# The last layer norm of a graph network, moved from its own stage into the third attention

## The chip, the cores and the metric

One core of a Trainium2 chip. The metric is the time on the device for one execution of the whole program, in microseconds (us); of several runs the median is taken.

## The reference, cut to what matters

The network runs four graph layers over 3125 nodes of 256 features and 50000 edges; each is followed by a residual and a layer norm. The part that the change touches is the end of the fourth layer, whose second attention (`_gat_layer`) is the third attention of this kind in the kernel if one counts by its loops (two attentions stand ahead of it), and the norm behind it:

```python
def _layernorm(x, axis=-1, eps=1e-05):
    m = jnp.mean(x, axis=axis, keepdims=True)
    v = jnp.var(x, axis=axis, keepdims=True)
    return (x - m) / jnp.sqrt(v + eps)

def _gat_layer(x, src, dst, n, W, a_src, a_dst, b):
    h = x @ W
    e = leaky_relu((h @ a_src)[src] + (h @ a_dst)[dst], 0.2)
    ex = jnp.exp(e - segment_max(e, dst)[dst])
    alpha = ex / segment_sum(ex, dst)[dst]
    return segment_sum(h[src] * alpha[:, None], dst) + b

h = relu(_gat_layer(x, src, dst, W1, ...))
h = relu(_gat_layer(h, src, dst, W2, ...))
x = _layernorm(x + h)          # the output
```

## The kernel before, in words

The nodes are cut into 25 blocks (`NB`) of 125 rows (`P`); `xs` holds all of them in on-chip memory, 125 partitions x 25 blocks x 256. An attention (`stage_attention`) treats the edges as a dense 3125 x 3125 matrix of counts. Its outer loop runs over 5 groups (`NG`) of 5 destination blocks (`GB`); its inner loop over the 25 source blocks, called chunks, c = 0 to 24. For a chunk:

- ScalarE (ACT) computes two exponentials of 125 x 625 (lines 1261 and 1263), since the leaky slope makes two candidates.
- VectorE (DVE) takes the greater of the two for a pair of chunks (line 1346), then caps it and multiplies it by the counts, which gives `p`, one of four slots (line 1357). Between these it works ahead on the next group's running maximum over the masks (`greatest`, lines 1286 and 1289; spread over the chunks 0 to 18), so the last group has none of it.
- TensorE (PE) multiplies `p` by the features into PSUM, 5 destination blocks per chunk (line 1403).

The order on each engine is written out by hand, with semaphores between the engines. ACT may start an even chunk c when DVE has made the `p` of all chunks up to c - 3 (the wait on `s_p` ahead of line 1261); ACT's odd chunk has no wait of its own. DVE starts the maximum of the pair (c, c+1) when both pairs of exponentials are there (`s_e`). DVE's `p` waits for a free slot (`s_pv`). After chunk 18 the next group's maxima are complete: PE transposes them after its chunk 19 (`turn`, line 1385), DVE computes limits from them (lines 1299 to 1309), PE spreads these after its chunk 21 (`rows`, line 1393), ACT copies them (lines 1252 and 1253) and only then starts the next group's exponentials.

A finished group is closed within the next one: `take` (lines 1315 to 1323, at chunk 1) divides by the sum and adds the bias, `settle` (lines 1335 and 1337, one block each at chunks 2 to 6) adds the positive part to `xs` and takes `bn_stats`. For the last group both come at the end.

The last norm is a stage of its own, `stage_last`, in a new block of engine programs: DVE aggregates the statistics of all 25 blocks (line 950), ACT takes one root (line 1818), DVE inverts it (line 955) and normalises the 25 blocks in place (line 960), and SP's queue stores a group of five blocks (640000 bytes) each time a group is done (line 1832). ACT's function tables are loaded by the compiler where a function needs another set; the attention loads that of Exp at its start (line 1237), the root in `stage_last` another (line 1818).

Of the kernel before, what the change touches and what calls it, by code (L numbers as in the profile page):

```python
# [12 lines left out]
F32 = mybir.dt.float32  # L13
# [4 lines left out]
ALU = mybir.AluOpType  # L18
ACT = mybir.ActivationFunctionType
# [3 lines left out]
P = 125  # L23
NB = N // P
# [4 lines left out]
LN_EPS = 1e-5  # L29
SLOPE = 0.2  # L30
GB = 5
NG = NB // GB
# [17 lines left out]
def sem_of(nc, ctx):  # L50

    def sem(name):
        TAKEN.append(nc.alloc_semaphore(name))
        return TAKEN[-1]
    return sem
# [533 lines left out]
def groups_of(tile):  # L589

    return [tile[:, g * GB:(g + 1) * GB] for g in range(NG)]
# [43 lines left out]
def blk(t, b):  # L635

    if isinstance(b, int):
        return t[:, b, :]
    return t[:, bass.ds(b, 1), :].rearrange("p a n -> p (a n)")


def col(t, b):
    return t[:, b:b + 1] if isinstance(b, int) else t[:, bass.ds(b, 1)]
# [303 lines left out]
def norm_factors(dve, k, s_var, s_root):  # L947

    for b in range(NB):
        dve.bn_aggr(k.mv[:, b, :], k.stats[:, b, :])  # L950
    dve.drain()  # L951
    dve.tensor_scalar(k.rstd[:], k.mv[:, :, 1], LN_EPS, None, ALU.add).then_inc(s_var, 1)  # L952
    dve.tensor_copy(k.mean[:], k.mv[:, :, 0])
    dve.wait_ge(s_root, 1)
    dve.reciprocal(k.rstd[:], k.rstd[:])  # L955
    dve.drain()  # L956


def norm_block(dve, k, out, b):
    return dve.tensor_scalar(out, blk(k.xs, b), col(k.mean, b), col(k.rstd, b), ALU.subtract, ALU.mult)  # L960
# [191 lines left out]
                                                 ALU.mult, ALU.add).then_inc(s_lo, 1)  # L1152


def stage_attention(nc, k, name, mx, finish, bias=None):

# [9 lines left out]
    with ExitStack() as ctx:  # L1168
        sb0, sem0 = sb_of(nc, ctx), sem_of(nc, ctx)
        sb = lambda n, s, d: sb0(f"{name}_{n}", s, d)  # L1170
        sem = lambda n: sem0(f"{name}_{n}")
# [10 lines left out]
        p = sb("p", [P, P_SLOTS, GB, P], F32)  # L1182
# [3 lines left out]
            "w", "qmax", "tr", "rcol", "bc", "r", "e", "x", "p", "pv", "out", "set"))  # L1186
        s_relu = sem("relu")
        s_seen = sem("seen")

        def spread(r):  # L1190
            return (k.ps[0:P, 5 + 2 * r, 0:4 * P].rearrange("p (j n) -> p j n", j=4),
                    k.ps[0:P, 6, r * P:(r + 1) * P])
# [6 lines left out]
        def e_slot(g, c):  # L1199

            return (g * UNITS + c // 2) % E_SLOTS
# [16 lines left out]
        with nc.Block() as block:  # L1218
            @block.sync
            def _(sp):  # L1220
# [11 lines left out]
                    body(g, False)  # L1232
                body(NG - 2, True)

            @block.scalar
            def _(act):
                act.preload_act_table(ACT.Exp)

                def relus(g):

                    for j in range(GB):
                        act.wait_ge(s_out, g * GB + (j + 1))
                        act.sem_inc(s_seen, 1)
                        act.activation(blk(k.y, g * GB + j), t[:, j, :], ACT.Relu).then_inc(s_relu, 1)

                def body(g, first, last):
                    act.wait_ge(s_bc, g + 1)
                    if not first:
                        act.wait_ge(s_e, g * NB)
                    for r in range(2):  # L1250
                        many, one = spread(r)
                        act.copy(rrow[:, r, 0:4, :], many)
                        act.copy(rrow[:, r, 4, :], one)
                    act.drain().then_inc(s_r, 1)
                    for c in range(NB):
                        u = g * UNITS + c // 2
                        if c % 2 == 0 and u >= E_SLOTS:
                            behind = 2 * E_SLOTS if c else 2 * E_SLOTS - 1
                            act.wait_ge(s_p, g * NB + (c - behind + 2))
                        m = e_slot(g, c)  # L1260
                        act.activation(e[:, m, 0, c % 2, :], rrow[:, 0].rearrange("p j n -> p (j n)"), ACT.Exp,  # L1261
                                       bias=k.q[:, c:c + 1])
                        act.activation(e[:, m, 1, c % 2, :], rrow[:, 1].rearrange("p j n -> p (j n)"), ACT.Exp,  # L1263
                                       bias=k.q_slope[:, c:c + 1]).then_inc(s_e, 1)
                        if c == 3 and not first and finish == "relu":
                            relus(g - 1)

                if finish == "relu":
                    act.sem_inc(s_relu, GB)
                groups(body)  # L1270
                if finish == "relu":
                    relus(NG - 1)

            @block.vector
            def _(dve):
# [51 lines left out]
                def settle(g, j):  # L1327

                    b = g * GB + j
                    if j == 0:  # L1330
                        dve.drain()
                    if finish == "relu":
                        return
                    if finish == "both":
                        dve.scalar_tensor_tensor(blk(k.xs, b), t[:, j, :], 0.0, blk(k.xs, b), ALU.max, ALU.add)
                        dve.drain()
                    dve.bn_stats(blk(k.stats, b), blk(k.xs, b))

                def body(g, first, last):
                    for c in range(NB):  # L1340
                        m = e_slot(g, c)
                        if c % 2 == 0:
                            many = min(2, NB - c)
                            dve.wait_ge(s_e, g * NB + (c + many))
                            x = e[:, m, 0, 0:many, :]
                            dve.tensor_tensor(x, x, e[:, m, 1, 0:many, :], ALU.max).then_inc(s_x, 1)  # L1346
                        if not last:
                            for n in maxima(g, c):
                                greatest(g + 1, n)
                        if c % GB == 0:  # L1350
                            dve.wait_ge(s_cnt[c // GB], g * 16 + 16)
                        if c == 1 and not first:
                            take(g - 1)
                        if g * NB + c >= P_SLOTS:
                            dve.wait_ge(s_pv, g * NB + (c - P_SLOTS + 1))
                        dve.wait_ge(s_x, g * UNITS + (c // 2 + 1))
                        dve.scalar_tensor_tensor(p[:, p_slot(g, c)], e[:, m, 0, c % 2, :].rearrange("p (j n) -> p j n", j=GB), 1.0,  # L1357
                                                 chunk(counts, c), ALU.min, ALU.mult).then_inc(s_p, 1)
                        if 2 <= c < 2 + GB and not first:
                            settle(g - 1, c - 2)  # L1360
                        if c == AHEAD - 1 and not last:
                            dve.drain().then_inc(s_qmax, 1)
                        if c == AHEAD + 2 and not last:
                            limits(g + 1)
# [6 lines left out]
                take(NG - 1)  # L1371
                for j in range(GB):
                    settle(NG - 1, j)

            @block.tensor
            def _(pe):
# [428 lines left out]
                out(NB - 1)  # L1805


def stage_last(nc, k, out):

    with ExitStack() as ctx:  # L1810
        sem = sem_of(nc, ctx)
        s_var, s_root, s_norm, s_store = sem("o_var"), sem("o_root"), sem("o_norm"), sem("o_store")
        rows = out.rearrange("(b p) d -> p b d", p=P)
        with nc.Block() as block:
            @block.scalar
            def _(act):
                act.wait_ge(s_var, 1)
                act.activation(k.rstd[:], k.rstd[:], ACT.Sqrt).then_inc(s_root, 1)  # L1818

            @block.vector  # L1820
            def _(dve):
                norm_factors(dve, k, s_var, s_root)
                for n in range(NG):
                    for b in range(n * GB, (n + 1) * GB):
                        norm_block(dve, k, blk(k.xs, b), b)
                    dve.drain().then_inc(s_norm, 1)  # L1826

            @block.sync
            def _(sp):
                for n in range(NG):  # L1830
                    sp.wait_ge(s_norm, n + 1)
                    sp.dma_start(rows[:, n * GB:(n + 1) * GB], groups_of(k.xs)[n]).then_inc(s_store, 16)
                sp.wait_ge(s_store, 16 * NG)


def program(nc, ins, outs):
    TAKEN.clear()
    with ExitStack() as ctx:
        sb = sb_of(nc, ctx)
        k = Core()  # L1840
# [26 lines left out]
        first = ExitStack()  # L1867
# [12 lines left out]
        with ExitStack() as att:  # L1880
            k.h = sb_of(nc, att)("h_att", [P, NB, D + 1], F32)
            mx = Maxima(nc, att, "m1")
# [18 lines left out]
        with ExitStack() as att:  # L1901
            mx = Maxima(nc, att, "m3")
            stage_project(nc, k, "p3", mx, k.xs, True, p3)
            stage_attention(nc, k, "t3", mx, "relu", ins["L3_gnn_b1"])
        with ExitStack() as att:
            mx = Maxima(nc, att, "m4")
            stage_project(nc, k, "p4", mx, k.y, False, p4)
            stage_attention(nc, k, "t4", mx, "both", ins["L3_gnn_b2"])
        stage_last(nc, k, outs["out"])


# [27 lines left out]
```

## Time and profile before

| what | us |
|---|---|
| runs timed | 3234.80, 3235.48, 3235.17; median 3235.17 |
| the profiled execution | 3236.36 |
| its span, first to last instruction | 3234.7 |
| last matmul of the last attention | ends at 3189.66 of the span |
| the stage of the last norm and its stores | 3196.6 to 3234.7 of the span |

The profile is of one execution. Its span runs from the first to the last instruction, and the execution's own time is 1.66 us longer. Times in the rows are counted from the start of the span. PE is the matrix engine, PEld its weight load, DVE the vector engine, ACT the scalar engine, POOL GpSimd, SP the engine whose queue issues most transfers; "PEclk" is the clock that TensorE was granted, as a share of 2.4 GHz.

### The profile page before, as it was taken

Reading aid. Unit: us, or ns where it says so; the run is one execution under the profiler, and the core shown is the slowest. Engines: PE = TensorE matmul, PEld = TensorE weight load, DVE = VectorE, ACT = ScalarE, POOL = GpSimd, SP = SyncE. Lnnn points to the kernel's source line nnn. Section 1 sums busy time; section 2 is a strip of 40 time slices with the busy share of each in tenths; the row PEclk is TensorE's granted clock in tenths of the full one; section 3 lists DMA queues with packets and bytes.
Section 4 is the critical chain, followed back from the end, with each engine's and each line's share of the span. In section 5 each row is a group of like instructions: output and inputs, shape, how many; then the busy total and the mean of one; then the engine's idle time right before and its main releaser. Section 6 shows DMA issues by size and latency. Waiting matters only on the chain. (4 is left out here: it accounts for less than half of the span.)

```text
span 3234.7 us, 51863 instructions
## 1 busy us (share of the span) xinstructions
PE 2821.1 (87%) x13972; PEld 1940.0 (60%) x13973; DVE 2264.9 (70%) x4982; ACT 1419.5 (44%) x2839; POOL 79.4 (2%) x118
## 2 busy tenths in 40 slices
PE   4999999985999999688896979999977989878884
PEld 2544444442666666477784646676745777667673
DVE  5899999994223222789974447777758889588994
ACT  1455555552000100365552125666645566355552
POOL 0000010110000000000000001000000000000000
PEclk8999999997999999899998989999988999989997
DMA  2122333444333332433205521000033431333311
GB/s 69 51 91 91 112 122 120 130 150 147 120 113 128 121 111 94 150 113 117 90 26 171 170 68 20 0 0 0 0 107 106 127 110 50 124 116 110 99 50 40
DMA packets 195993, 302.02 MB, mean 93 GB/s; under 512 B 32997, under 2 KB 173332, under 8 KB 195892
## 3 DMA queue, kind: packets, MB, share of 16 engines
q1 hardware_dynamic: 184164, 254.31, 25.3%
q0 software_dynamic: 11728, 46.45, 4.0%
q8 instruction: 53, 0.87, 0.1%
q14 instruction: 48, 0.39, 0.0%
HBM read 252.71 MB, written 47.98 MB: 93 GB/s over the span
## 5 line engine op out<-in xcount | busy, mean ns | idle before, releaser
L1403 PE MATMUL ps<-h_att,t_p 125*125 125x257 f32 x3750 | 862.8, 389 | 93.5 <-DVE t_p L1357 63.4
L1403 PEld LDWEIGHTS ps<-h_att,t_p 125*125 125x125 f32 x3750 | 703.4, 191 | 245.4 <-DVE t_p L1357 105.3
L1261 ACT ACTIVATE t_e<-t_rrow,q 125x625 f32<-125x625 f32 x375 | 303.6, 810 | 282.7 <-DVE t_p L1357 279.7
L1357 DVE SCALAR_TENSOR_TENSOR t_p<-t_e,m_counts 125x625 f32<-125x625 f32 x375 | 299.1, 805 | 33.5 <-PE ps L1403 22.5
L1346 DVE TENSOR_TENSOR t_e<-t_e 125x1250 f32<-125x1250 f32 (+1 forms) x195 | 273.9, 1405 | 59.5 <-ACT t_e L1263 57.8
L829 PE MATMUL ps<-parts_a,a_ring 125*125 125x512 f16 x1250 | 281.1, 382 | 39.4 <-PEq L600 37.1
L1263 ACT ACTIVATE t_e<-t_rrow,q_slope 125x625 f32<-125x625 f32 x375 | 300.2, 801 | 0.0
L487 ACT ACTIVATE r_e<-ps 125x512 f32<-125x512 f32 x254 | 152.0, 598 | 325.7 <-PE ps L530 325.7
L425 DVE TENSOR_SCALAR marks<-t_iota,begin,key 125x1050 f16<-125x1050 uint16 x508 | 279.9, 551 | 0.1
L547 PE MATMUL ps<-r_e,dst_hot 125*42 125x257 f32 x1016 | 274.2, 392 | 0.0
L541 PE MATMUL ps<-marks,low_hot 125*128 125x504 f16 x1524 | 273.7, 314 | 0.0
L829 PEld LDWEIGHTS ps<-parts_a,a_ring 125*125 125x125 f16 x1250 | 171.7, 138 | 138.7 <-issue 43.1
L896 DVE TENSOR_TENSOR g_z<-ps,g_z_lo 125x256 f32<-125x256 f32 x75 | 31.8, 425 | 314.8 <-ACT g_z_lo L864 314.1
L1289 DVE SCALAR_TENSOR_TENSOR m_qmax<-m_masks,q,m_qmax 125x625 f32<-125x625 bf16 x288 | 249.3, 866 | 4.0 <-DVE m_qmax L1289 0.5
L864 ACT ACTIVATE g_z_lo<-ps 125x256 f32<-125x256 f32 x75 | 28.7, 383 | 468.7 <-PE ps L831 468.7
L529 PE MATMUL ps<-w_hi_e,f_hilo 128*125 128x256 f16 x508 | 132.7, 286 | 77.5 <-DVE f_hilo L402 72.9
L541 PEld LDWEIGHTS ps<-marks,low_hot 125*128 125x128 f16 x1524 | 131.0, 98 | 97.4 <-issue 3.2
L529 PEld LDWEIGHTS ps<-w_hi_e,f_hilo 128*125 128x125 f16 x508 | 69.4, 137 | 191.8 <-issue 148.4
L424 DVE TENSOR_SCALAR low_hot<-lo_iota,low 125x128 f16<-125x128 f16 x508 | 129.1, 254 | 60.1 <-PE ps L541 38.2
L547 PEld LDWEIGHTS ps<-r_e,dst_hot 125*42 125x42 f32 x1016 | 100.7, 119 | 110.4 <-issue 61.5
L1551 PE MATMUL ps<-mw_hi,m_ut_hi 128*125 128x512 f16 x400 | 154.7, 387 | 13.1 <-ACT m_ut_hi L1631 12.9
L829 PE MATMUL ps<-parts_c,a_ring 125*125 125x512 f16 x625 | 142.1, 385 | 26.0 <-PEq L1120 26.0
(247 smaller groups left out, 4108.7 us busy)
## 6 DMA issues: line engine op xcount, KB each, us to landing
a_ring<-a_dram SPq DMA_DIRECT2D x100, 781.2 KB, 4.3
m_masks<-m_dram SPq DMA_DIRECT2D x75, 781.2 KB, 5.9
m_counts<-a_dram SPq DMA_DIRECT2D x75, 781.2 KB, 4.5
ea<-in_eaT SPq DMA_DIRECT2D x255, 125.0 KB, 2.1
a_dram<-a_out POOLq DMA_DIRECT2D x25, 781.2 KB, 3.9
m_dram<-m_out POOLq DMA_DIRECT2D x25, 781.2 KB, 3.9
gi_staged<-in_L_gnn_w SPq DMA_DIRECT2D x10, 512.0 KB, 5.9
xs<-in_x POOLq DMA_DIRECT2D x1, 3125.0 KB, 35.2
```

The costliest lines, as they stand in the source:

```text
L425: dve.tensor_scalar(marks[:, i], k.t_iota[:].rearrange("p c w -> p (c w)"), begin, key[:, tile[i]], ALU.add, ALU.is_equal).then_inc(s_mark ...
L529: pe.matmul(mlp[:, i], f_hilo[:, i, :], w_hi[:], start=True, stop=False, skip_group_check=True)
L541: mm = pe.matmul(k.ps[:, 3 * h + m, 0:(end - c) * W], low_hot[:, i, :], marks[:, i, c * W:end * W], start=(first and i == 0 and m < 2), st ...
L547: mm = pe.matmul(esum(h), dst_hot[:, i, :], r[:, i, :], start=False, stop=False, skip_group_check=True)
L829: pe.matmul(k.ps[0:P, bank, :], a_ring[0:P, i, c * P:(c + 1) * P], parts[:, c, :], start=(c == 0), stop=False)
L1261: act.activation(e[:, m, 0, c % 2, :], rrow[:, 0].rearrange("p j n -> p (j n)"), ACT.Exp, bias=k.q[:, c:c + 1])
L1263: act.activation(e[:, m, 1, c % 2, :], rrow[:, 1].rearrange("p j n -> p (j n)"), ACT.Exp, bias=k.q_slope[:, c:c + 1]).then_inc(s_e, 1)
L1289: dve.scalar_tensor_tensor(qmax[:], chunk(masks, c), k.q[:, c:c + 1], qmax[:], ALU.add, ALU.max).then_inc(s_max, 1)
L1346: dve.tensor_tensor(x, x, e[:, m, 1, 0:many, :], ALU.max).then_inc(s_x, 1)
L1357: dve.scalar_tensor_tensor(p[:, p_slot(g, c)], e[:, m, 0, c % 2, :].rearrange("p (j n) -> p j n", j=GB), 1.0, chunk(counts, c), ALU.min, A ...
L1403: mm = pe.matmul(k.ps[0:P, j, 0:D + 1], p[:, p_slot(g, c), j, :], k.h[:, c, :], start=(c == 0), stop=(c == NB - 1))
L1551: pe.matmul(ps_m[1][:, n, :], ut_hi[:, 0, c, :], part_w[:, c, n * 512:(n + 1) * 512], start=(c == 0 and part_w is w2_hi), stop=False, skip ...
```

## The change

The norm goes into the attention for this one call. One group late, in chunk 7, DVE aggregates the five blocks' statistics (`variances`); in chunk 12 ACT takes their root (`roots`); in chunk 16 DVE inverts it and makes the shift (`factors`); in chunk 18 ACT normalises the five blocks in place (`normalise`), and POOL's queue stores each block (128000 bytes) as it is done. For the last group all of it comes at the end. `stage_last` is gone.

```diff
-def stage_attention(nc, k, name, mx, finish, bias=None):
+def stage_attention(nc, k, name, mx, finish, bias=None, out=None):
...
+        if out is not None:
+            shift = sb("shift", [P, NB], F32)
+            s_var, s_root, s_shift, s_norm, s_store = (sem(v) for v in ("var", "root", "shift", "norm", "store"))
+            out_rows = out.rearrange("(b p) d -> p b d", p=P)
...
+            if out is not None:
+                @block.gpsimd
+                def _(pool):
+                    for b in range(NB):
+                        pool.wait_ge(s_norm, b + 1)
+                        pool.dma_start(out_rows[:, b], k.xs[:, b]).then_inc(s_store, 16)
+                    pool.wait_ge(s_store, 16 * NB)
...
+                def roots(g):
+                    of = slice(g * GB, (g + 1) * GB)
+                    act.wait_ge(s_var, g + 1)
+                    act.activation(k.rstd[:, of], k.rstd[:, of], ACT.Sqrt).then_inc(s_root, 1)
+
+                def normalise(g):
+                    act.wait_ge(s_shift, g + 1)
+                    for b in range(g * GB, (g + 1) * GB):
+                        act.activation(k.xs[:, b, :], k.xs[:, b, :], ACT.Identity, bias=shift[:, b:b + 1],
+                                       scale=k.rstd[:, b:b + 1]).then_inc(s_norm, 1)
...
                         if c == 3 and not first and finish == "relu":
                             relus(g - 1)
+                        if c == 12 and not first and out is not None:
+                            roots(g - 1)
+                        if c == 18 and not first and out is not None:
+                            normalise(g - 1)
...
+                if out is not None:
+                    roots(NG - 1)
+                    normalise(NG - 1)
...
+                def variances(g):
+                    of = slice(g * GB, (g + 1) * GB)
+                    dve.drain()
+                    for b in range(g * GB, (g + 1) * GB):
+                        dve.bn_aggr(k.mv[:, b, :], k.stats[:, b, :])
+                    dve.drain()
+                    dve.tensor_scalar(k.rstd[:, of], k.mv[:, of, 1], LN_EPS, None, ALU.add).then_inc(s_var, 1)
+
+                def factors(g):
+                    of = slice(g * GB, (g + 1) * GB)
+                    dve.wait_ge(s_root, g + 1)
+                    dve.reciprocal(k.rstd[:, of], k.rstd[:, of])
+                    dve.drain()
+                    dve.scalar_tensor_tensor(shift[:, of], k.mv[:, of, 0], -1.0, k.rstd[:, of], ALU.mult,
+                                             ALU.mult).then_inc(s_shift, 1)
...
                         if 2 <= c < 2 + GB and not first:
                             settle(g - 1, c - 2)
+                        if c == 7 and not first and out is not None:
+                            variances(g - 1)
+                        if c == 16 and not first and out is not None:
+                            factors(g - 1)
...
                 for j in range(GB):
                     settle(NG - 1, j)
+                if out is not None:
+                    variances(NG - 1)
+                    factors(NG - 1)
...
-def stage_last(nc, k, out):
...
-            stage_attention(nc, k, "t4", mx, "both", ins["L3_gnn_b2"])
-        stage_last(nc, k, outs["out"])
+            stage_attention(nc, k, "t4", mx, "both", ins["L3_gnn_b2"], outs["out"])
```

## Rows read from the trace of the kernel before

**Rows 1.** The page's part 1: busy time and share of the span by engine.

```profile
PE 2821.1 (87%) x13972; PEld 1940.0 (60%) x13973; DVE 2264.9 (70%) x4982; ACT 1419.5 (44%) x2839; POOL 79.4 (2%) x118
```

**Rows 2.** Timeline of the end: start us, us, engine, line, operation [idle before <-releaser].

```profile
3189.69 0.17 DVE L1315 TENSOR_SCALAR t_den<-ps 125x5 f32<-125x5 f32 x1 [7.86 <-PE ps L1403]
...
3196.15 0.43 DVE L1337 BATCH_NORM_STATS2 stats<-xs 125x6 f32<-125x256 f32 x1
3196.85 1.28 ACT L1818 ACT_TABLE_LOAD   x1 [19.96 <-PEq L1218]
3196.88 1.76 DVE L950 BATCH_NORM_AGGREGATE mv<-stats 125x2 f32<-125x6 f32 x25 [0.30 <-PEq L1218]
3198.72 0.18 DVE L952 TENSOR_SCALAR rstd<-mv 125x25 f32<-125x25 f32 x1
...
3198.93 0.23 ACT L1818 ACTIVATE rstd<-rstd 125x25 f32<-125x25 f32 x1 [0.80 <-DVE rstd L952]
3199.19 0.32 DVE L955 RECIPROCAL rstd<-rstd 125x25 f32<-125x25 f32 x1 [0.21 <-ACT rstd L1818]
3199.58 9.01 DVE L960 TENSOR_SCALAR xs<-xs,mean,rstd 125x256 f32<-125x256 f32 x25
3201.34 21.62 SPq L1832 DMA_DIRECT2D out_x<-xs  x5
```

**Rows 3.** Waits of SP's queue at the end: waited for, us in total, times, longest.

```profile
SPq L1814 <- DMA out_x<-xs: 11.4, 1, 11.4
```

**Rows 4.** Timeline of the last attention's group 3, chunks 7 to 24, cut.

```profile
3091.44 0.82 ACT L1261 ACTIVATE t_e<-t_rrow,q 125x625 f32<-125x625 f32 x1 [2.34 <-DVE t_p L1357]
...
3095.69 1.46 DVE L1346 TENSOR_TENSOR t_e<-t_e 125x1250 f32<-125x1250 f32 x1
...
3107.15 0.80 ACT L1263 ACTIVATE t_e<-t_rrow,q_slope 125x625 f32<-125x625 f32 x1
...
3108.47 0.81 DVE L1357 SCALAR_TENSOR_TENSOR t_p<-t_e,m_counts 125x625 f32<-125x625 f32 x1
3109.19 0.87 DVE L1289 SCALAR_TENSOR_TENSOR m_qmax<-m_masks,q,m_qmax 125x625 f32<-125x625 bf16 x1
...
3110.69 1.46 DVE L1346 TENSOR_TENSOR t_e<-t_e 125x1250 f32<-125x1250 f32 x1
...
3114.61 4.60 PE L1403 MATMUL ps<-h_att,t_p 125*125 125x257 f32 x20 [0.68 <-DVE t_p L1357]
...
3126.30 0.57 ACT L1252 COPY t_rrow<-ps 125x500 f32<-125x500 f32 x1 [6.14 <-PE ps L1393]
...
3127.40 0.30 ACT L1253 COPY t_rrow<-ps 125x125 f32<-125x125 f32 x1
3127.80 0.82 ACT L1261 ACTIVATE t_e<-t_rrow,q 125x625 f32<-125x625 f32 x1
```

**Rows 5.** Timeline of ACT in an earlier projection: a normalisation by Identity and its follower.

```profile
2445.01 0.60 ACT L1027 ACTIVATE xs<-xs,p_shift,rstd  x1
2445.51 0.78 ACT L1033 COPY h_att<-ps 125x256 f32 x2
```

**Rows 6.** Timeline of the last group, 4: PE's last stretch, and DVE's chunks 12, 13.

```profile
3143.55 46.11 PE L1403 MATMUL ps<-h_att,t_p 125*125 125x257 f32 x210 [0.24 <-DVE t_p L1357]
...
3157.29 1.53 DVE L1357 SCALAR_TENSOR_TENSOR t_p<-t_e,m_counts 125x625 f32<-125x625 f32 x2
```

**Rows 7.** Timeline of PE behind two changes of group, both after 2.77 us idle.

```profile
2922.81 9.40 PE L1403 MATMUL ps<-h_att,t_p 125*125 125x257 f32 x33 [2.77 <-DVE t_t L1323]
...
3064.75 4.62 PE L1403 MATMUL ps<-h_att,t_p 125*125 125x257 f32 x20 [2.77 <-DVE t_t L1323]
```

**Rows 8.** Windows around these two: us, engines busy (xcount), PEclk, DMA share, GB/s.

```profile
2920.00:2930.00 10.00, 7.22 (x27) 5.96 (x27) 9.63 (x18) 3.76 (x6) 0.00 (x0) 0.83 0.00 0
...
3061.00:3071.00 10.00, 6.79 (x31) 5.14 (x30) 9.67 (x18) 4.70 (x7) 0.00 (x0) 1.00 0.00 0
```

**Rows 9.** POOL's stores in an early stage: KB each, median us from issue to landing.

```profile
e_dram<-e_out POOLq DMA_DIRECT2D x2, 84.3 KB, 3.8
```

More of the change, by code:

```diff
@@ L1805, in _ @@
                 out(NB - 1)
-def stage_last(nc, k, out):
[L1810 to L1833, printed above, removed]
 def program(nc, ins, outs):
```

## The prediction

> **What bounds the kernel now.** The page comes first: PE is busy 87% of the span and DVE 70% [rows 1], but both are means over stages, and this change lives in two places only: the end, and groups 1 to 4 of the last attention. So the timeline of the end is read next, then that of one group. In the end [rows 2] the reader sees that the last matmul releases DVE at 3189.69, that DVE closes the last group until 3196.6 (3196.15 + 0.43), and that the stage of the norm then takes DVE until 3208.6 (3199.58 + 9.01). The span ends at 3234.7. What ends it is the stores: SP issues five from 3201.34, is done issuing at 3222.96, and waits 11.4 more [rows 3], until 3234.36. PE does nothing for the last 45.0 us. Within a group [rows 4] the reader sees another limit: while DVE still has the next group's maxima to make, chunks 0 to 18, PE and ACT both wait for its `p`, so what holds DVE up holds all up. From chunk 18 on PE has no gap of note up to the next group's rows, and ACT's copy waits 6.14 us for them.
>
> **The end: what is removed and added.** Closing the group stays as it is, to 3196.6. Then only five blocks are left. Aggregating: 1.76 us for 25 [rows 2] is 0.07 each, 0.36 for five, with a drain before and the sum with its drain after (0.3) 0.67. Root 0.23 and 0.03 for the signal; its table load falls into ACT's idle time behind the last exponential, since the load at 3196.85 ran ahead of the wait that held the root until 3198.93 [rows 2]. Inverting and shift, with signals, 0.5 at most (the inversion of all 25 took 0.32). ACT begins to normalise at 3198.1. An Identity of this shape takes 0.60 and lets the next one start after 0.50 [rows 5], so the first block is done at 3198.7, the fifth at 3200.7.
>
> Stores: before, 25 blocks took 33.0 us, 3201.34 to 3234.36 [rows 2, 3]. A small store by POOL lands 3.8 us after its issue [rows 9]; with that for the first block, the other 24 take 29.2, 1.22 each. Five blocks then need 3.8 + 4 x 1.22 = 8.7 from 3198.7 on: 3207.4, and the span ends 0.34 later as now, at 3207.7. That is **27.0 us less**. The ends: if the five land side by side, the last lands 3.8 after 3200.7, 30 less; if they start only when all are there and take a fifth of the 33.0 besides the 3.8, 23.4 less. I take the middle because both rows are stores of about this size.
>
> **Inside groups 1 to 3: what is added,** told on group 3 of [rows 4]; the order of work is the same in all three.
> - Chunk 7: `variances` stands in DVE's queue with the next pair's maximum behind it, and DVE has no idle time: **0.67**, in full.
> - Chunk 12: ACT starts this chunk's exponentials at 3091.44 and ends them at 3092.96 (0.82, the second 0.80 and 0.72 later). Now two table loads and the root come ahead of chunk 13: 1.28 + 0.23 + 1.28, some 0.05 for starts. Chunk 13 takes 1.52 more: 3097.32. DVE wanted the pair at 3095.69 [rows 4]: **1.67** late. ACT's slack there is only 1.3 us.
> - Chunks 16 to 18: `factors` follows the `p` of 3108.47, at 3109.19; it holds DVE 0.37 and its shift is out at 3109.68. ACT, done with chunk 18's exponentials at 3107.95 (3107.15 + 0.80), now waits 1.7 us on it, with the normalisation and chunk 19's exponentials queued behind. Five blocks at 0.50 [rows 5], then 1.52: 3113.74 with the signal. DVE wanted the pair (18, 19) at 3110.69: **3.05** late, the 0.37 included. DVE's own new wait, for the root, costs nothing, as the root is done in chunk 12.
>
> That is 5.39 a group and **16.2** for three. It is not given back: PE's idle time before chunk 18, 0.68 now, grows to 3.7, and from there to ACT's copy at 3126.30 PE, DVE's limits and PE's rows follow one another, and the next group hangs on them. The ends: DVE's own 1.04 a group, 3.1 in all, if ACT's additions were hidden; the upper end is the dearer table switch below.
>
> **Group 4** has no maxima and PE sets the pace: 210 records of 21 chunks in 46.11 us [rows 6], 2.2 a chunk, chunk 12 due at 3161.1. Its `p` is ready at 3158.1 [rows 6], 3.0 ahead. It comes later by 0.67 and by the whole of ACT's addition, some 2.85, as there is no slack: **0.5** late. At chunk 18 PE's queue of four `p` covers ACT's halt to 0.1. Without this cover group 4 would cost 5 us as the others do.
>
> **PE's clock.** In the nine changes of group with 2.77 us of idle PE in the three attentions, the clock fell to 1.2 GHz behind seven; two kept 2.4 GHz, one of each stands in [rows 7]. Where it fell, the mean granted clock of 10 us is 0.83, else 1.00 [rows 8]: 1.7 us of full-clock time are lost. There they cost nothing, because DVE is the limit. The new idle time at chunk 18 is longer, 3.7, and PE is the limit behind it. Three groups x 1.7 x 7/9 is **4.0**; the ends are 0 and 5.1. The shorter new gap at chunk 12 lies where PE has slack, and I put it at nothing.
>
> POOL has nothing else to do in this stage, and its 25 issues have nobody behind them but the end; the early stores, 0.64 MB a group of some 70 us, run beside loads that SP asks for a group ahead. Both at nothing; SP's queue loses its five stores.
>
> **Sum:** -27.0 + 16.2 + 0.5 + 4.0 = -6.3. The profiled execution took 3236.36, 1.66 more than its span and 1.19 more than the median, 3235.17; so 3230.1 by its own time, **3229.0** by the median.
>
> A table switch is taken as its load, 1.28 [rows 2]; a drain of ACT costs 0.10 (3127.40 + 0.30 to 3127.80 in [rows 4]). No row has a load right behind running exponentials. The Trainium skill (ScalarE: Activation LUTs, section What ACT_TABLE_LOAD costs) counts a drain of about 1.38 us beside the load, 2.66 a switch, and its section Table sets: the hidden batching unit advises to batch by set, which speaks against this change; by that figure the eight switches inside would add an estimated 11 us and the time would be about 3240.
>
> **Rivals.**
> - *A dearer table switch; slower.* Each switch stops ACT between running exponentials, so it may cost more than the load alone. Were it two loads' time, 2.56, the chunk 12 halts would grow by 2.56 in groups 1 to 3 and about 2.5 in group 4, 10.2 in all: 3239. It turns the sign from 0.78 us more per switch (6.3 / 8). Against it: the drain of 0.10 [rows 4]. The page just named has the same mechanism. Chance 0.14.
> - *The clock holds.* Then 4.0 less: 3225. For it: two of nine gaps. Against it: the gap is longer than those. With it goes that the five last stores land side by side, 3 less. Chance 0.18.
> - *The stores are still the end.* If POOL's early stores were not done by the last group, 33 us of stores would stay and only the 16.2 + 0.5 + 4.0 be paid, at most 3255. Against it: 8.7 us of stores in a group of 70. With it I count whatever else holds DVE up from POOL. Chance 0.06.
>
> **How the numbers follow.** 0.2% of 3235 is 6.5 us, about what a measurement of this kernel can tell from no change; so faster begins below 3228.7 and slower above 3241.6. The forecast has 0.62 and lies on that edge: by its own bounds (stores and clock, 3226 to 3232) I count 0.25 of it as faster, 0.37 as the same. The clock's rival is faster, 0.18. The switch's is the same in 0.08, slower in 0.06; the last is the same in 0.03 and slower in 0.03. Faster 0.43, same 0.48, slower 0.09. The range goes from 3222 (clock held, stores side by side: 3229 - 4 - 3) to 3237, short of the full switch price.
>
> **What would show it.** From last matmul to the end of the span: 18 us instead of 45. In groups 1 to 3: two loads of 1.28 on ACT in chunk 12 and the pair's maximum about 1.7 late; at chunk 18 DVE idle about 2.7 on ACT, PE idle 3.7, and a granted clock under 1.00 behind it. From one group's `take` to the next, 5.4 more, or 7 where the clock falls. PE in group 4 nearly without a gap. The prediction is wrong if loads leave more than 0.1 around them, if the gap at chunk 18 leaves the clock at 2.4 GHz, or if the last stores take other than 8.7.

## The result, and the profile after

The changed kernel takes 3228.32 us (median; 3225.53 to 3233.12) against 3235.48 for the kernel before, timed beside it. The ratio is 0.9978, with a 95% interval of 0.9971 to 0.9986: 7.2 us less, 4.5 to 9.4 by the interval. The profiled execution took 3226.28, its span is 3224.7. On the page ACT and POOL have gained instructions, DVE has lost some [rows 1]:

```profile
PE 2824.5 (88%) x13972; PEld 1944.4 (60%) x13973; DVE 2257.3 (70%) x4969; ACT 1442.9 (45%) x2876; POOL 92.8 (3%) x143
```

That says little of the time. Two views do. The first is the timeline of the end, which answers to [rows 2] (start us, us, engine, line, operation, idle before and releaser):

```profile
3208.46 0.16 DVE L1347 TENSOR_SCALAR t_den<-ps 125x5 f32<-125x5 f32 x1 [7.22 <-PE ps L1460]
...
3214.92 0.43 DVE L1369 BATCH_NORM_STATS2 stats<-xs 125x6 f32<-125x256 f32 x1
3215.42 0.44 DVE L1376 BATCH_NORM_AGGREGATE mv<-stats 125x2 f32<-125x6 f32 x5
3215.94 0.17 DVE L1378 TENSOR_SCALAR rstd<-mv 125x5 f32<-125x5 f32 x1
3216.15 0.21 ACT L1262 ACTIVATE rstd<-rstd 125x5 f32<-125x5 f32 x1 [16.75 <-DVE rstd L1378]
...
3216.85 2.56 ACT L1268 ACTIVATE xs<-xs,t_shift,rstd 125x256 f32<-125x256 f32 x5 [0.50 <-DVE t_shift L1386]
3217.74 2.61 POOL L1244 DMA_DIRECT2D out_x<-xs  x5 [27.84 <-ACT xs L1268]
```

From DVE's `take`, released by the last matmul, to the end of the span are 16.2 us (3208.46 to 3224.7) instead of 45.0: **28.8 less**. DVE's closing of the group (3208.46 to 3215.35) is what it was; behind it come 1.5 us of factors, 2.56 of normalising on ACT, and five stores.

The second is the row of `take` in each group, which marks one round of the outer loop (same columns):

```profile
2918.53 0.15 DVE L1347 TENSOR_SCALAR t_den<-ps 125x5 f32<-125x5 f32 x1
...
2996.20 0.16 DVE L1347 TENSOR_SCALAR t_den<-ps 125x5 f32<-125x5 f32 x1
...
3074.09 0.16 DVE L1347 TENSOR_SCALAR t_den<-ps 125x5 f32<-125x5 f32 x1
...
3151.00 0.16 DVE L1347 TENSOR_SCALAR t_den<-ps 125x5 f32<-125x5 f32 x1
```

With the 3208.46 above the rounds take 77.67, 77.89, 76.91 and 57.46 us. The same rows of the kernel before stand at 2921.68, 2992.46, 3063.61, 3133.09 and 3189.69 (the last is in [rows 2]): 70.78, 71.15, 69.48 and 56.60. So the groups take 6.89, 6.74, 7.43 and 0.86 more, **21.9** in all. 28.8 less and 21.9 more is 6.9 less. The other 3.15 by which the two spans differ lie ahead of the first `take`, in code that is the same in both; that part differs from execution to execution by as much (in the runs below the first `take` stands between 2918.2 and 2926.9).

Group 3, the stretch of [rows 4], shows where a round's 7.4 went. The pair (8, 9), behind chunk 7, stood here before:

```profile
3086.04 1.46 DVE L1346 TENSOR_TENSOR t_e<-t_e 125x1250 f32<-125x1250 f32 x1
```

and after, with the chunks 12 and 18 behind it:

```profile
3097.63 1.45 DVE L1396 TENSOR_TENSOR t_e<-t_e 125x1250 f32<-125x1250 f32 x1
...
3103.75 0.80 ACT L1288 ACTIVATE t_e<-t_rrow,q_slope 125x625 f32<-125x625 f32 x1
...
3104.57 1.28 ACT L1262 ACT_TABLE_LOAD   x1
3105.86 0.21 ACT L1262 ACTIVATE rstd<-rstd 125x5 f32<-125x5 f32 x1
3106.09 1.28 ACT L1286 ACT_TABLE_LOAD   x1
3107.38 0.82 ACT L1286 ACTIVATE t_e<-t_rrow,q 125x625 f32<-125x625 f32 x1
...
3108.94 1.46 DVE L1396 TENSOR_TENSOR t_e<-t_e 125x1250 f32<-125x1250 f32 x1 [1.57 <-ACT t_e L1288]
...
3122.90 2.57 ACT L1268 ACTIVATE xs<-xs,t_shift,rstd 125x256 f32<-125x256 f32 x5 [1.69 <-DVE t_shift L1386]
...
3126.91 1.46 DVE L1396 TENSOR_TENSOR t_e<-t_e 125x1250 f32<-125x1250 f32 x1 [2.55 <-ACT t_e L1288]
...
3130.83 6.29 PE L1460 MATMUL ps<-h_att,t_p 125*125 125x257 f32 x20 [3.66 <-DVE t_p L1407]
```

The reader sees two halts of DVE on ACT, 1.57 where ACT changes its function table twice around the root (chunk 12), 2.55 where ACT has first waited 1.69 for DVE's shift and then normalised five blocks (chunk 18). Each delays DVE by 0.1 more than the wait shown, since an instruction that waits for nothing starts a little before the one ahead of it ends (3108.47 + 0.81 and 3109.19 in [rows 4]). So the delay is read from the maxima themselves, counted from `take` in each trace: the pair (8, 9) comes 23.54 behind it instead of 22.43, (12, 13) 34.85 instead of 32.08, (18, 19) 52.82 instead of 47.08. That is 1.11 by the variances of chunk 7, 1.66 by chunk 12 and 2.97 by the chunks 16 to 18; the 1.69 that are left of the round's 7.43 come after. Behind the second halt, PE has been idle for 3.66 us and its next twenty matmuls take 6.29, against 0.68 and 4.60 before [rows 4]. The windows behind the three chunks 18 show why (us, busy and count of PE, PEld, DVE, ACT, POOL; granted clock; DMA share; GB/s):

```profile
2974.00:2984.00 10.00, 9.07 (x38) 7.74 (x39) 6.59 (x14) 4.46 (x6) 0.00 (x0) 0.83 0.48 160
3052.00:3062.00 10.00, 9.40 (x38) 7.94 (x39) 6.37 (x13) 4.46 (x6) 0.00 (x0) 0.83 0.50 162
3129.00:3139.00 10.00, 8.17 (x32) 6.88 (x33) 6.61 (x11) 5.16 (x7) 0.00 (x0) 0.83 0.27 82
```

The clock, 0.83 on the mean of ten us, was at 1.2 GHz for a part of each.

### The profile page after: what moved, and what is told of

The parts are those of the page before. It is cut to its first block and busy times, and to the rows that moved or that the text cites. A ratio compares the mean times of both kernels' runs of the same rounds, so it can differ in the third digit from the quotient of the medians.

```text
span 3224.7 us, 51904 instructions
## 1 busy us (share of the span) xinstructions
PE 2824.5 (88%) x13972; PEld 1944.4 (60%) x13973; DVE 2257.3 (70%) x4969; ACT 1442.9 (45%) x2876; POOL 92.8 (3%) x143
## 5 line engine op out<-in xcount | busy, mean ns | idle before, releaser
L1407 DVE SCALAR_TENSOR_TENSOR t_p<-t_e,m_counts 125x625 f32<-125x625 f32 x375 | 298.5, 804 | 27.8 <-PE ps L1460 16.5
```

## The experiments

Every kernel was timed beside the kernel before on the same chip; the ratio is to that. "Rounds" are the times from `take` to `take`, as above.

**Are POOL's stores free inside the groups?** Only the last group is normalised; the other twenty blocks are stored as DVE leaves them.

```diff
-                        pool.wait_ge(s_norm, b + 1)
+                        if b < NB - GB:
+                            pool.wait_ge(s_raw, b + 1)
+                        else:
+                            pool.wait_ge(s_norm, b - (NB - GB) + 1)
...
-                        if c == 12 and not first and out is not None:
-                            roots(g - 1)
-                        if c == 18 and not first and out is not None:
-                            normalise(g - 1)
...
-                            variances(g - 1)
-                        if c == 16 and not first and out is not None:
-                            factors(g - 1)
+                            dve.drain().then_inc(s_raw, GB)
```

> Groups 0 to 3 are stored as they stand after their statistics, without root, factors and normalisation (this part of the output is left out); only group 4 is normalised. POOL's early stores stay, started from DVE in chunk 7. If the sum is made of a saved end and of costs that the norm's work has inside groups 1 to 3, this run has the saved end alone: PE's last matmul to the end of the span 16.3 us, from one take to the next 70.8, 71.2, 69.5 as before the change, and 28 to 29 us less than before, about 3207. Rival, the stores themselves cost inside the groups (POOL's issues or its transfers beside DVE and the loads): then the groups stay longer than before by 1 to 3 us each and the time is 3210 to 3216.

Measured: ratio 0.9907 (0.9892 to 0.9922), 3208.81 us against 3239.59. Rounds 71.03, 71.04, 69.70, 56.60, end 16.2. The rounds are within 0.3 of those before, with four groups' stores among them: the stores cost nothing there, and the end is not held by earlier stores. The 0.2 more in groups 1 and 3 stand behind chunk 7, where this run has its drain. All of the 21.9 is the work on ACT and DVE and what follows from it.

**What is the table switch worth?** In groups 0 to 3 the root is replaced by a copy that needs no other table, so these blocks are divided by the variance itself.

```diff
-                    act.activation(k.rstd[:, of], k.rstd[:, of], ACT.Sqrt).then_inc(s_root, 1)
+                    act.activation(k.rstd[:, of], k.rstd[:, of], ACT.Sqrt if g == NG - 1 else ACT.Identity).then_inc(s_root, 1)
```

> In groups 1 to 4 the root of chunk 12 is computed by Identity, which needs no other table (so the normalisation of groups 0 to 3 is by the variance, not its root). If the two loads of 1.28 make the wait of chunk 12, DVE's 1.58 us on ACT there goes to nothing in groups 1 to 3, the same in group 4 is worth 0.5 to 0.9, and with the lower clock that follows that gap the time is 5 to 8 us under the changed kernel's 3228.3, 3220 to 3223. If the switch costs nothing beyond what PE's clock and the wait of chunk 18 take anyway, 3226 to 3229.

Measured: ratio 0.9964 (0.9950 to 0.9977), 3226.17 us. Rounds 76.23, 76.24, 76.20, 57.11: 4.1 us less than the changed kernel's. DVE's waits for ACT's exponentials in this stretch:

```profile
DVE t_e L1396 <- ACT t_e L1288: 20.3, 6, 4.2
```

Six waits of 20.3 us: three of 4.2 at the start of a group, as before, and three of some 2.55 at chunk 18. The three at chunk 12 are gone, 5.0 us of delay, and group 4 takes 0.35 less. That makes 5.3, of which 4.1 came. Groups 1 and 2 gained 1.44 and 1.65, group 3 only 0.71, and the window behind its chunk 18 shows why:

```profile
3125.00:3135.00 10.00, 7.67 (x26) 6.29 (x27) 5.95 (x7) 5.66 (x8) 0.00 (x0) 0.66 0.29 82
```

There the clock stayed at 1.2 GHz for twice as long as in the changed kernel.

**What is the normalisation in chunk 18 worth?** Root and factors stay, the twenty blocks are not normalised.

```diff
-                        pool.wait_ge(s_norm, b + 1)
+                        if b < NB - GB:
+                            pool.wait_ge(s_raw, b + 1)
+                        else:
+                            pool.wait_ge(s_norm, b - (NB - GB) + 1)
...
-                        if c == 18 and not first and out is not None:
-                            normalise(g - 1)
...
+                            dve.drain().then_inc(s_raw, GB)
```

> Everything stays but the five normalisations on ACT in chunk 18 of groups 1 to 4 (groups 0 to 3 are stored unnormalised; this part is left out). Theory: DVE's 2.55 us on ACT at chunk 18 goes, 0.35 for the factors stays; three groups give 7.7, and PE's gap of 3.0 to 3.7 shrinks to about 1, so the granted clock stays at 1.00 behind it, 1.7 each, 5 more: 12 to 13 under 3228.3, about 3216. If the clock behind the gap costs nothing: about 3220.5.

Measured: ratio 0.9943 (0.9929 to 0.9956), 3222.42 us. Rounds 73.83, 73.82, 72.69, 57.82: 11.8 us less in all. The waits and the window behind group 3's chunk 18:

```profile
DVE t_e L1398 <- ACT t_e L1292: 17.4, 6, 4.2
```

```profile
3120.00:3130.00 10.00, 9.62 (x45) 8.02 (x44) 9.67 (x14) 6.10 (x9) 0.00 (x0) 1.00 0.17 63
```

The three waits of 2.55 are gone (7.65), and with them PE's gap and the fall of the clock. The 4.1 that the waits do not explain would be the clock's price, less what this run's extra drain costs (group 4 takes 0.36 more than in the changed kernel); the next run measures the clock alone.

**What is the clock worth?** PE multiplies something into an unused part of PSUM ahead of its chunks 12 and 18 in groups 1 to 3. The halts of DVE stay as they are.

```diff
+                        if out is not None and not first and not last:
+                            for _ in range({12: 4, 18: 6}.get(c, 0)):
+                                pe.matmul(k.ps[0:P, 6, 256:512], k.ident[0:P, 0:P], k.h[:, c, 0:D], start=True,
+                                          stop=True, skip_group_check=True)
```

> The changed kernel with four matmuls of 125 x 256 ahead of PE's chunk 12 and six ahead of its chunk 18 in groups 1 to 3, into a part of PSUM that nobody reads: some 1.7 and 2.6 us of work in gaps of 2.3 and 3.0 to 3.7. Nothing else changes. If the lower clock behind these gaps costs 1.7 us each, as I put it for chunk 18, the granted clock stays at 1.00 there and three groups give 4 to 5.5: 3223 to 3224.5. If the clock is without effect on the time, 3228; if the added matmuls hold up the products, above 3228.

Measured: ratio 0.9962 (0.9948 to 0.9975), 3227.25 us. Rounds 76.22, 76.23, 75.24, 57.47: 1.45, 1.66 and 1.67 less than the changed kernel's, 0 in group 4. The timeline at group 3's chunk 18, and the windows behind the three:

```profile
3131.17 2.76 PE L1458 MATMUL ps<-h_att,ident 125*125 125x256 f32 x12
...
3134.99 4.60 PE L1464 MATMUL ps<-h_att,t_p 125*125 125x257 f32 x20 [1.07 <-DVE t_p L1407]
```

```profile
2978.00:2988.00 10.00, 8.93 (x44) 7.50 (x43) 8.17 (x10) 7.53 (x11) 0.00 (x0) 1.00 0.44 135
3055.00:3065.00 10.00, 8.92 (x44) 7.47 (x44) 8.26 (x12) 6.76 (x10) 0.00 (x0) 1.00 0.46 148
3131.00:3141.00 10.00, 8.93 (x44) 7.50 (x43) 8.38 (x10) 7.32 (x11) 0.00 (x0) 1.00 0.33 101
```

Twenty matmuls take 4.60 again. The clock's price in the changed kernel is **4.8 us**, and with the clock held the three rounds are 5.44, 5.08 and 5.76 above those before, 16.3.

In the changed kernel the clock also fell behind two of the three chunks 12 (0.83 in the windows from 2955 and 3034, 1.00 in that from 3112), and the fillers ahead of chunk 12 held it there (1.00). This cost nothing. In group 1 the maximum of the pair (18, 19), in the changed kernel, is this row:

```profile
2971.01 1.46 DVE L1396 TENSOR_TENSOR t_e<-t_e 125x1250 f32<-125x1250 f32 x1 [2.55 <-ACT t_e L1288]
```

and in this run, behind its `take`:

```profile
2925.78 0.16 DVE L1347 TENSOR_SCALAR t_den<-ps 125x5 f32<-125x5 f32 x1
...
2978.27 1.46 DVE L1396 TENSOR_TENSOR t_e<-t_e 125x1250 f32<-125x1250 f32 x1 [2.55 <-ACT t_e L1288]
```

From `take` these are 52.48 (from 2918.53) and 52.49; in group 2 they are 52.47 and 52.50. So the whole 4.8 belongs to the three falls behind chunk 18, 1.6 each.

**The changed kernel again,** beside the next three on their chip.

> The changed kernel as it is, beside the others on their chip: ratio to the kernel before 0.997 to 0.999 as measured, take to take about 77.7, 77.9, 76.9 and 57.5 us, with the granted clock under 1.00 behind chunk 18 of each of groups 1 to 3.

Measured: ratio 0.9982 (0.9973 to 0.9991), 3230.80 us against 3237.07. Rounds 77.65, 77.91, 76.93, 57.47, each within 0.03 of those above.

**A root in ACT's idle time.** The root goes behind chunk 24's exponentials, where ACT waits for the next group's rows, and the table of the exponentials is loaded back at once; the factors go to chunk 8 of the next group, and the blocks are normalised one at a time in chunks 9 to 17.

```diff
-                        if c == 12 and not first and out is not None:
-                            roots(g - 1)
-                        if c == 18 and not first and out is not None:
-                            normalise(g - 1)
+                        if c in (9, 11, 13, 15, 17) and g >= 2 and out is not None:
+                            normalise(g - 2, (c - 9) // 2)
+                    if not first and out is not None:
+                        roots(g - 1)
+                        if not last:
+                            act.preload_act_table(ACT.Exp)
+                        else:
+                            for j in range(GB):
+                                normalise(g - 1, j)
...
-                        if c == 16 and not first and out is not None:
-                            factors(g - 1)
+                        if c == 8 and g >= 2 and out is not None:
+                            factors(g - 2)
...
```

> The same norm with ACT's part moved: the root of group g-1 comes behind chunk 24 of group g, where ACT waits some 6 us for PE's rows (the table of Exp is loaded back there too), factors in chunk 8 of the group after, and one block is normalised in each of the chunks 9, 11, 13, 15, 17 of it; group 3's comes behind chunk 24 of the last group. Theory: only DVE's 0.77 and 0.35 a group stay, each block's 0.50 fits in ACT's idle time of 1.3 us a pair, no gap of PE grows, the clock has no new fall: 4 us inside in place of 22, so 17 to 19 under the changed kernel, about 3210. Rival, the normalisation is dear wherever it stands (0.50 a block on ACT shows in full, or the table comes back late at the change of group by 1 to 3 us): 3214 to 3222.

Measured: ratio 0.9933 (0.9920 to 0.9947), 3214.03 us. Rounds 71.58, 73.10, 71.76, 59.13, end 16.2. The loads cost nothing in the idle time: group 1, which has nothing to normalise yet, takes 0.80 more than before, the price of the variances in chunk 7. But groups 2 to 4 take 1.95, 2.28 and 2.53 more. Two rows of the timeline, of groups 2 and 4:

```profile
3018.79 0.60 ACT L1268 ACTIVATE xs<-xs,t_shift,rstd 125x256 f32<-125x256 f32 x1 [7.98 <-DVE t_shift L1392]
...
3160.95 1.46 DVE L1402 TENSOR_TENSOR t_e<-t_e 125x1250 f32<-125x1250 f32 x1 [2.75 <-ACT t_e L1288]
```

ACT reaches chunk 9 early and then waits 7.98 us for factors that DVE makes in its own chunk 8. With the wait in its queue ACT loses its lead, and DVE waits for it afterwards. Counted from `take`, group 2's pair (8, 9), behind the variances, comes 0.77 later than before, and the pair (10, 11), behind the factors, 2.29. The misplaced steps were the variances and, above all, the factors.

**SP's queue for the last five stores.**

```diff
+                if out is not None:
+                    for b in range(NB - GB, NB):
+                        sp.wait_ge(s_norm, b + 1)
+                        sp.dma_start(out_rows[:, b], k.xs[:, b]).then_inc(s_last, 16)
+                    sp.wait_ge(s_last, 16 * GB)
...
-                    for b in range(NB):
+                    for b in range(NB - GB):
```

> The changed kernel with the last group's five stores issued by SP's queue, block by block, the earlier ones by POOL as before. POOL's five are all moved 1.9 us behind the last issue, but the span ends 3.1 us after the last byte, where SP's end came 0.34 us behind its last landing. If the queue's end is POOL's own cost, SP saves up to 2.7 but moves 640000 bytes at 112 GB/s, 5.7 us, in place of 2.7: 3227 to 3230. If the rate belongs to the size of the store and not to the queue: 3225.5. If the end belongs to the program: 3231.

Measured: ratio 0.9980 (0.9970 to 0.9989), 3230.75 us; end 16.8. No difference from the 3230.80 beside it. SP's wait at the end (its issues start at 3220.98, the span ends at 3228.7):

```profile
SPq L1223 <- DMA out_x<-xs: 5.1, 1, 5.1
```

SP's stores move at some 110 GB/s and the span ends 0.4 after the last of them. POOL's, below, move twice as fast, and the span ends later behind them: the two differences nearly cancel.

**Both edits together:** the diff of the idle root and that of SP's last stores.

> ACT's part as in the run with the root in the idle time, and the last group's stores by SP's queue. The two edits touch different stretches, so their differences should add: 3209 to 3212 where the idle root gives 3210 and SP's stores are neutral.

Measured: ratio 0.9939 (0.9925 to 0.9952), 3216.13 us; rounds 71.57, 73.09, 71.77, 59.12, end 16.5. As the idle root alone.

**All in idle places.** As the idle root, but the variances go to chunk 20, where DVE has no more maxima to make, the factors behind chunk 24, and in the last group the blocks are normalised in chunks 13 to 21.

```diff
-                        if c in (9, 11, 13, 15, 17) and g >= 2 and out is not None:
-                            normalise(g - 2, (c - 9) // 2)
+                        at = 13 if last else 9
+                        if c in range(at, at + 2 * GB, 2) and g >= 2 and out is not None:
+                            normalise(g - 2, (c - at) // 2)
...
-                        if c == 7 and not first and out is not None:
+                        if c == 20 and not first and out is not None:
                             variances(g - 1)
...
-                        if c == 8 and g >= 2 and out is not None:
-                            factors(g - 2)
...
+                    if not first and out is not None:
+                        factors(g - 1)
```

> The run with the root in ACT's idle time left 1.1 to 2.8 us of DVE waiting on ACT in groups 2 to 4, because ACT stood 5.5 to 8.0 us before the factors of DVE's chunk 8 and had lost its lead. Now all of DVE's part lies where DVE waits as well: variances in chunk 20, ahead of the 1.2 us in which DVE waits for PE's transposes, factors behind chunk 24, in the 4.2 us in which it waits for the next group's exponentials; the blocks are normalised in chunks 9 to 17 as before, in the last group in 13 to 21. If only the places made the cost, take to take is within 0.5 of 70.8, 71.2, 69.5 and 56.6, the tail stays 16.2, and the time is 27 to 29 under the kernel before, ratio 0.991. If ACT's 0.50 a block costs by itself, 2.5 a group more, ratio 0.993 to 0.994.

Measured: ratio 0.9908 (0.9891 to 0.9924), 3205.11 us against 3235.32. The rows of `take`, and where the root stands in group 2:

```profile
2918.97 0.15 DVE L1354 TENSOR_SCALAR t_den<-ps 125x5 f32<-125x5 f32 x1
...
2989.75 0.16 DVE L1354 TENSOR_SCALAR t_den<-ps 125x5 f32<-125x5 f32 x1
...
3047.11 1.28 ACT L1262 ACT_TABLE_LOAD   x1
...
3048.63 1.28 ACT L1298 ACT_TABLE_LOAD   x1
...
3052.43 0.57 ACT L1277 COPY t_rrow<-ps 125x500 f32<-125x500 f32 x1 [2.52 <-PE ps L1457]
...
3060.54 0.15 DVE L1354 TENSOR_SCALAR t_den<-ps 125x5 f32<-125x5 f32 x1
...
3129.99 0.15 DVE L1354 TENSOR_SCALAR t_den<-ps 125x5 f32<-125x5 f32 x1
...
3186.59 0.17 DVE L1354 TENSOR_SCALAR t_den<-ps 125x5 f32<-125x5 f32 x1 [7.52 <-PE ps L1467]
```

Rounds 70.78, 70.79, 69.45, 56.60: the same as before the change to 0.4, and end 16.3. The run moves three things at once and does not part them. Both table loads are done 2.5 us before ACT's copy gets its rows. The whole norm costs no more inside than leaving it out did in the first run, and the kernel is some 30 us faster than the one before and 23 faster than the changed one.

## Why the prediction was right, and where it was off

The forecast was 6.3 less, the result 7.2 less. The sign and the mechanisms inside the groups held; the step of the last stores was wrong by the prediction's own last sign, as they took other than 8.7. That the total is so near is in part luck: the end saved 1.8 more than forecast, and group 4 and the clock cost 1.2 more.

- **The end: 27.0 forecast, 28.8 measured.** The stores were mis-sized. From the first block done to the end of the span the working had 8.7 + 0.34; it is 7.3 (the first of five at 3216.85 + 0.6 to 3224.7). The trace of after gives 2.3 from issue to landing (DMA issues of the last five: KB each, median us), not the 3.8 taken from [rows 9]:

```profile
out_x<-xs POOLq DMA_DIRECT2D x5, 125.0 KB, 2.3
```

  The issues, not the transfers, are spaced: 0.52 each. The windows of the last microseconds show the transfers side by side, at over 200 GB/s, and a last one in which nothing moves though the span has not ended:

```profile
3219.00:3220.00 1.00, 0.00 (x0) 0.00 (x0) 0.00 (x0) 0.41 (x1) 1.00 (x3) 0.50 0.67 211
3220.00:3221.00 1.00, 0.00 (x0) 0.00 (x0) 0.00 (x0) 0.00 (x0) 0.36 (x1) 0.50 0.76 232
3221.00:3222.00 1.00, 0.00 (x0) 0.00 (x0) 0.00 (x0) 0.00 (x0) 0.00 (x0) 0.50 0.48 153
3222.00:3223.00 1.00, 0.00 (x0) 0.00 (x0) 0.00 (x0) 0.00 (x0) 0.00 (x0) 0.50 0.00 0
```

  So the bound "side by side" was the nearer one for the transfers: the last bytes are out by 3222.0, 4.5 us after the first block is done, where 8.7 were forecast and that bound had 5.8. But from there to the end of the span are some 2.7 us where the working had 0.34, read behind SP's stores, and that took back over half of what the transfers gained. Most of the 2.7 is a drain with which POOL's own program ends (line, engine, operation, count; shortest, median and longest in ns; first and last start):

```profile
L1222 POOLq DRAIN  x3: 34/34/2089, 1361.1 to 3222.4; - x3
```

  The longest, 2.09 us, is the last and ends at 3224.44. The last experiment has the same 2.09. With SP's queue for the last five stores POOL's drain takes 1.68, but it starts at 3195.3, long before the end, and SP's takes 0.01: that is why the span ends 0.4 behind SP's stores. The two misses, transfers that were faster and a drain that the working did not have, partly cancel. The Trainium skill (DMA: Bandwidth & Descriptors, section Anatomy of one DMA — SWDGE (gpsimd) path) fits a DMA of POOL's queue as 2.0 us and its bytes at 436 GB/s; for 128000 bytes that is an estimated 2.3, and the trace of after agrees.

- **Chunks 7, 12, and 16 to 18: 5.39 a group forecast.** By the delays of DVE's maxima, 0.67 became 0.77 in groups 1 and 2 and 1.1 in group 3, where DVE stood idle for 0.43 ahead of the last of the variances' instructions; 1.67 stayed 1.67; 3.05 became 2.98. With the clock held, the three groups cost 16.3 where 16.2 was forecast. That they are not given back later is shown too: with the clock held the rounds of groups 1 and 3 grow by the sum of the delays, and that of group 2 by 0.36 less, as a halt that DVE had there before is gone.
- **Group 4: 0.5 forecast, 0.86 measured.** PE covers nearly all, and chunk 18 costs it nothing: its last 130 records run from 3179.97 to the end without a gap. The term put the delays of chunks 7 and 12 together against a cover of 3.0; but 0.51 are left without the table switch, which come right behind the variances (PE's gap of 0.23 at 3170.94, in what was one stretch in [rows 6]), and the switch adds 0.35. DVE waits 2.91 at chunk 12 and 3.30 at chunk 18, and PE's long stretch has few gaps (timeline of group 4):

```profile
3170.94 37.49 PE L1460 MATMUL ps<-h_att,t_p 125*125 125x257 f32 x170 [0.23 <-DVE t_p L1407]
...
3177.54 1.46 DVE L1396 TENSOR_TENSOR t_e<-t_e 125x1250 f32<-125x1250 f32 x1 [2.91 <-ACT t_e L1288]
...
3190.41 1.46 DVE L1396 TENSOR_TENSOR t_e<-t_e 125x1250 f32<-125x1250 f32 x1 [3.30 <-ACT t_e L1288]
```

- **The clock: 4.0 forecast, 4.8 measured.** The size of a fall, 1.7 by [rows 8], is 1.45 to 1.67. What was off was 7/9: it fell behind all three chunks 18. The term for chunk 12, nothing, held: the clock fell behind two of the three and no time went with it.
- **The rivals.** The dearer table switch falls: the first load starts 0.02 after the exponentials end (3103.75 + 0.80, 3104.57), and from there to the next exponential are 2.83, two loads of 1.28, the root's 0.21 and 0.06. The Trainium skill (ScalarE: Activation LUTs, section What ACT_TABLE_LOAD costs) counts some 1.38 of drain beside each load; these rows show none of it. The Trainium skill (ScalarE: Activation LUTs, section Table sets: the hidden batching unit) advises to batch calls by set; chunk 12 agrees, where the switches cost 5.0 us in three groups. Where ACT has nothing to do, as in the last experiment, they cost nothing. The clock's rival falls with the windows at 0.83, though its other half, stores side by side, came true. That stores remain the end, or hold DVE up, falls with the first experiment.

What stays open: what POOL's drain of 2.09 us waits for, and why the clock fell behind two of the three gaps of 2.34 us at chunk 12 and not behind the third.

## What to carry to other kernels

A tail that uses one engine and one queue is worth moving into the loop, but the loop's own slack has to be read engine by engine: here the gain at the end was 28.8 us, and three quarters of it were given back because the added work stood ahead of the instructions that the limiting engine waited for. The same work costs nothing where its engine waits anyway, so look first for the idle time of each engine in a round, and put every step of the chain, the small ones that release others too, into it. A halt that leaves PE idle can cost the clock behind it as well, 1.6 us here where PE set the pace and nothing where it did not, and a few filler matmuls bought that back.

## What the runs showed of the hardware

- The same five blocks of 128000 bytes went out at 211 to 232 GB/s by POOL's queue and at some 110 by SP's, yet took about as long to the end of the span, 16.2 and 16.8 from the last `take`.
- A drain of POOL behind its last stores took 2.09 us, 2.7 with what follows it; SP's, behind its own, took 0.01.
- Two table loads between running exponentials took their own 1.28 each and 0.06 beside them.
- Six filler matmuls that take 2.76 us of an idle stretch kept the granted clock at 2.4 GHz behind it, in three of three cases; without them it fell in three of three, with 3.02, 3.02 and 3.66 us of idle PE ahead of it.
